# Normalising each attention group on GpSimd instead of VectorE

### What does this kernel compute?

```python
seq = (x @ W_seq).reshape(N, H, DH)              # N 4096, H 16, DH 64
score1 = jnp.einsum('nhd,d->hn', seq, a1)
score2 = jnp.einsum('nhd,d->hn', seq, a2)
scores = jax.nn.leaky_relu(score1[:, :, None] + score2[:, None, :], 0.2)
scores = scores + (1.0 - adj)[None, :, :] * MASK_VAL
attn = jax.nn.softmax(scores, axis=-1)
hidden = jnp.einsum('hij,jhd->ihd', attn, seq).reshape(N, D_IN)
hidden = jax.nn.elu(hidden @ W_out + b_out)
out = _layernorm(x + hidden)
```

### What was edited?

The last three combining steps (product with the reciprocal of the sums, cast to 16 bits, subtraction that leaves the low part) leave VectorE's program. GpSimd does them in the same order, group after group, once VectorE has signalled the scaled reciprocals (`den_step`). The count of VectorE's combining signals falls from 6 to 4 a group. GpSimd also waits until the values made in `vbuf` are used up (`rhs_made`).

```diff
+            def normalise(g):
+
+                pool.wait_ge(s.den_step, 4 + g)
+                nc.gpsimd.tensor_tensor(ev[:, :, 0, 0:DH], ev[:, :, 0, 0:DH],
+                                        den[:, 1, :].unsqueeze(2).to_broadcast([P, BLK, DH]), ALU.mult)\
+                    .then_inc(s.norm_step, 1)
+                pool.wait_ge(s.norm_step, 2 * g + 1)
+                if g > 0:
+                    pool.wait_ge(s.hid_stored, 2 * g * DMA)
+                if g + NB < G:
+                    pool.wait_ge(s.rhs_made, g + NB + 2 if g + NB + 1 < G else G)
+                nc.gpsimd.tensor_copy(hid_part[0], ev[:, :, 0, 0:DH]).then_inc(s.norm_step, 1)
+                pool.wait_ge(s.norm_step, 2 * g + 2)
+                nc.gpsimd.tensor_tensor(hid_part[1], ev[:, :, 0, 0:DH], hid_part[0], ALU.subtract)\
+                    .then_inc(s.hout_made, 1)
+
+            for g in range(G):
+                normalise(g)
...
             def combine(step, g, head, part):
-                at = 6 * g
+                at = 4 * g
...
-                elif step == 5:
-                    dve.wait_ge(s.den_step, 4 + g)
-                    nc.vector.tensor_tensor(ev[:, :, 0, 0:DH], ev[:, :, 0, 0:DH],
-                                            den[:, 1, :].unsqueeze(2).to_broadcast([P, BLK, DH]), ALU.mult)\
-                        .then_inc(s.mix_step, 1)
-                elif step == 6:
-                    dve.wait_ge(s.mix_step, at + 5)
-                    if g > 0:
-                        dve.wait_ge(s.hid_stored, 2 * g * DMA)
-                    nc.vector.tensor_copy(hid_part[0], ev[:, :, 0, 0:DH]).then_inc(s.mix_step, 1)
-                elif step == 7:
-                    dve.wait_ge(s.mix_step, at + 6)
-                    nc.vector.tensor_tensor(hid_part[1], ev[:, :, 0, 0:DH], hid_part[0], ALU.subtract)\
-                        .then_inc(s.hout_made, 1)
...
-                    for n in {10: [0], 11: [1], 12: [2, 3], 13: [4, 5], 14: [6], 15: [7]}.get(q, []):
+                    for n in {10: [0], 11: [1], 12: [2, 3], 13: [4]}.get(q, []):
                         combine(n, *done)
...
-            for n in range(8):
+            for n in range(5):
                 combine(n, G - 1, H - 1, NB - 1)
```

More of the change, by code:

```diff
@@ L193, in build @@
             pos_made neg_made neg_used rhs_step rhs_made v_step bank_ready bank_free
-            mix_step den_step hout_made hid_stored stage_loaded
+            mix_step den_step norm_step hout_made hid_stored stage_loaded
             wo_read wo_step wo_stored wo_loaded b_loaded half_made o_written
```

### What did one profiled run look like?

How to read it: one execution, slowest core, us unless ns; L and a number is a source line. 1 busy time by engine, 2 the same in 40 slices (tenths; PEclk the granted TensorE clock), 3 DMA queues, 4 the chain that set the end, 5 groups by cost and what they waited for, 6 DMA issues and landing times.

```text
span 2704.8 us, 89603 instructions
## 1 busy us (share of the span) xinstructions
PE 2624.5 (97%) x37132; PEld 2250.3 (83%) x37132; DVE 2420.8 (89%) x4504; ACT 2114.5 (78%) x2030; POOL 134.5 (5%) x149
## 2 busy tenths in 40 slices
PE   7999998799999999999999999999999999899998
PEld 3555554799999999999999999999999999744443
DVE  6887777999999999999999999999999998666666
ACT  6666565899999999999999999999999999522222
POOL 2333000300000000000000000000000000000000
PEclk9999999899999999999999999999999999999999
DMA  8776664111111121111111111111111111355554
GB/s 227 185 192 178 142 155 120 37 43 32 36 44 32 36 44 32 36 44 32 37 42 34 36 42 34 36 39 37 36 38 38 37 32 32 103 139 150 159 144 131
DMA packets 319511, 204.42 MB, mean 76 GB/s; under 512 B 280848, under 2 KB 281360, under 8 KB 315280
## 3 DMA queue, kind: packets, MB, share of 16 engines
q1 hardware_dynamic: 298512, 127.21, 19.8%
q0 software_dynamic: 7040, 41.95, 7.7%
q10 hardware_dynamic: 13824, 33.56, 3.2%
HBM read 164.13 MB, written 55.31 MB: 81 GB/s over the span
## 4 chain that ended last, share of the span: by engine, by line
PE 76%; issue 15%; DVE 4%; DMA 2%; POOL 1%; SPq 1%; ACT 1%; DVEq 0%; POOLq 0%; ACTq 0%
PE ps L960 67%; PE ps L894 3%; PE ps L896 3%; PE ps L895 3%; DVE prod L582 1%; PE ps L907 1%; DMA adj_in<-in_adj 1%; DMA a_row<-in_L_gnn_a 1%; DVE xT_lo L566 1%; SPq L311 1%; DVE s L585 0%; DVE row L585 0%; ACT state L485 0%; PE ps L882 0%; POOL rstd L412 0%
## 5 line engine op out<-in xcount | busy, mean ns | idle before, releaser
L485 ACT ACTIVATE state<-s1row,s 128x1024 int8<-128x1024 f32 x1536 | 1617.5, 1138 | 45.4 <-PE ps L960 45.4
L960 PE MATMUL ps<-rhs,state 128*128 128x130 f16 x16384 | 1219.8, 220 | 15.9 <-DVE neg L712 15.9
L960 PE MATMUL ps<-rhs,neg 128*128 128x130 f16 x16384 | 1221.3, 220 | 2.5 <-DVE neg L712 2.5
L960 PEld LDWEIGHTS ps<-rhs,state 128*128 128x128 fp8e4 x16384 | 1003.4, 97 | 16.6 <-issue 16.4
L960 PEld LDWEIGHTS ps<-rhs,neg 128*128 128x128 fp8e4 x16384 | 1003.4, 97 | 2.9 <-issue 2.8
L697 DVE SCALAR_TENSOR_TENSOR state<-state,adjT 128x512 uint32<-128x512 uint32 x1024 | 705.6, 689 | 26.8 <-ACT state L485 24.3
L712 DVE TENSOR_SCALAR neg<-state 128x1024 uint16<-128x1024 uint16 x1024 | 429.1, 424 | 0.1
L684 DVE TENSOR_SCALAR state<-s1row,s 128x1024 uint8<-128x1024 f32 x512 | 384.7, 751 | 0.0
L894 PE MATMUL ps<-w_hi,xT_hi 128*128 128x512 f16 x512 | 195.7, 382 | 17.3 <-DVE xT_lo L566 15.4
L894 PE MATMUL ps<-o_w,hT_hi 128*128 128x512 f16 x512 | 194.7, 380 | 11.8 <-DMA hT_lo<-hid_d 11.8
L510 ACT ACTIVATE ev<-ps 128x1040 f32<-128x1040 f32 x128 | 132.8, 1037 | 88.7 <-PE ps L960 88.7
(11 more groups left out here) (91 smaller groups left out, 1772.4 us busy)
## 6 DMA issues: line engine op xcount, KB each, us to landing
adj_in<-in_adj POOLq DMA_DIRECT2D x32, 1024.0 KB, 10.0
s1row<-s_d SPq DMA_DIRECT2D x63, 512.0 KB, 4.3
xin<-in_x SPq DMA_DIRECT2D x32, 512.0 KB, 9.6
seq_d<-seq_o ACTq DMA_DIRECT2D x64, 256.0 KB, 4.7
hid_d<-vbuf SPq DMA_DIRECT2D x128, 128.0 KB, 2.4
xres<-in_x SPq DMA_DIRECT2D x32, 512.0 KB, 5.0
out<-ybuf ACTq DMA_DIRECT2D x32, 512.0 KB, 5.1
stage<-seq_d SPq DMA_DIRECT2D x60, 256.0 KB, 2.9
```

The lines of the kernel that those rows point to most:

```text
L485: nc.scalar.activation(state[:, slot, jj, :].bitcast(I8), s1row[:, slot_row, :], ACT.Sign, scale=-1.0, bias=ns2[:, head, j:j + 1]).then_in ...
L960: return nc.tensor.matmul(ps[:, k, br * V2:(br + 1) * V2], m[:, sl, jj, k * P:(k + 1) * P].bitcast(F8), rhs[:, par, j, br, :], start=start ...
```

### How fast was the old version?

| what | value |
|---|---|
| time, median of 3 | 2706.98 us (2706.97 to 2708.11) |
| profiled execution, its time / its span | 2706.51 / 2704.8 us |
| TensorE busy (PE) | 2624.5 us, 97% |
| VectorE busy (DVE) | 2420.8 us, 89% |
| ScalarE busy (ACT) | 2114.5 us, 78% |
| GpSimd busy (POOL) | 134.5 us, 5% |
| the chain that ended last | PE 76%, of it L960 67%; issue 15%; DVE 4% |
| GpSimd L389 product, 128x512 f32 | x6, mean 1288 ns |
| GpSimd L394 cast to f16, 128x520 | x6, mean 865 ns |
| GpSimd L396 subtraction to f16, 128x520 | x6, mean 1270 ns |
| store of a group, `hid_d<-vbuf` | x128, 2.4 us from issue to landing |

### Faster or slower?

Run time stayed within half a per cent, up by 0.42%.

The changed kernel took 2719.64 us (median of 6, 2715.46 to 2725.94), the kernel before, beside it, 2707.97 us (median of 6). The ratio is 1.0042 with a 95% interval of 1.0031 to 1.0053: 11.7 us slower.

The account below looks back on a forecast made before the run. TensorE was taken to bound the attention stage; VectorE's loss of 2.0 us less 1.6 relieved gave 0.4 against 0.46 us of slack a group. Small TensorE waits add about 2 us: 2709 us, between 2705 and 2726.

Parts of the forecast that it names:

- the likeliest outcome: Whole kernel: a time within 0.2% of before, chance 0.55, against 0.42 for slower and 0.03 for faster.
- TensorE sets the attention stage: Attention stage, 700 to 2320 us: TensorE busy 1620.00 of 1620.00 us, so relieving VectorE brings no gain; faster given 0.03.
- VectorE is relieved of 1.6 us a group: Each attention group: three instructions of 692, 420 and 684 ns leave VectorE, about 1.6 us after overlaps of some 0.08 us.
- VectorE loses 2.0 us a group to GpSimd: Beside GpSimd's steps, VectorE is held up some 2.0 us a set: 9.8 us lost beside about 4.6 sets, 480 to 500 us.
- The net, 0.4 us: Each attention group: VectorE loses 2.0 us and is relieved of 1.6, so works 0.4 us longer.
- Normalising takes about 4 us and is not late: GpSimd's division in a group: about 4 us with waits, from sums at 1411.1 to ScalarE's evacuation at 1419.46 us.
- VectorE has 0.46 us of slack a group: Attention stage: VectorE idle 25.7 us in about 55.8 groups of 29.05 us, 0.46 us a group.
- 0.03 to 0.05 us: Attention groups: TensorE waits a little in some, 0.03 to 0.05 us a group over 64, adding about 2 us.
- The strongest way to the other side: GpSimd holds VectorE up 2.4 us a group; VectorE needs 0.34 us more than TensorE: about 2729 us. Slower overall given 0.42.
- The tail moves by under 1 us: Tail of the kernel: its time changes by under 1 us.
- +2 us forecast: Whole kernel: TensorE's small waits over 64 groups add about 2 us; forecast 2709 us.

### Why was the prediction right in its range and missed the likeliest outcome?

The main cause: the three GpSimd instructions hold up VectorE's mask instructions by 2.04 us a group, while VectorE is relieved of 1.61 us. It is busy 29.16 us a group instead of 28.73, which is more than fits beside TensorE's 29.04 us, and TensorE waits 0.19 us a group for the last mask. Adding the same GpSimd work without relieving VectorE raised its busy time to 30.75 us and the kernel from 2711.31 to 2817.16 us; keeping all signals and shrinking GpSimd's instructions to one column gave 2710.88 us, no loss that can be told from none (ratio 1.0002, 0.9986 to 1.0018).

Point by point:

- TensorE sets the attention stage, so relief of VectorE can bring no gain. Right. With VectorE at 27.12 us a group (GpSimd's instructions on one column) the time was that of before.
- VectorE is relieved of 1.6 us a group. Right: with GpSimd's instructions on one column it was busy 1.61 us less than before, of which about 0.1 us is a difference between executions.
- VectorE loses 2.0 us a group to GpSimd, read from 20 us of the first groups, in which GpSimd had worked beside it before. Right: 2.04 in the change, 2.02 with the work added. That it came so close has some luck in it: those groups hold a fourth, small GpSimd instruction, a copy of 128x8, which the change doesn't have. The net, 0.4 us, was right as well: 0.43.
- Normalising takes about 4 us and is not late. Right: 3.8 us, with 4.7 us left.
- VectorE has 0.46 us of slack a group. This is the step that failed. It was the mean idle time from 700 to 2320 us, and the stretch ends with groups in which VectorE makes no new values and has more time. In 40 full groups its idle time is 1161.60 - 1149.17 = 12.4 us, 0.31 a group, and not all of that can be used: in the changed kernel, where VectorE is the limit, 0.07 us a group is left idle (1169.28 - 1166.33 = 2.95 us in 40 groups), and with the work added 0.10. So 0.24 us of slack were taken up, against 0.43 us of longer work, and each full group grows by the other 0.19 us. The prediction had put that at 0.03 to 0.05 us.
- The strongest way to the other side was that GpSimd holds VectorE up for 2.4 us a group, for a time of about 2729 us. It was 2.04 us. With the slack as it was, 2.0 us were enough to make the kernel slower.
- The tail moves by under 1 us. The part behind the last evacuation took 355.2 us after 354.1 in the two profiled executions; in the four other kernels that were run it took 354.2 to 356.1 us, so this says nothing against it.
- Hence +2 us forecast, and 11.7 us measured. The mechanism was as forecast, though TensorE waits in every full group and not in some. The time of 2719.64 us lay inside the range of 2705 to 2726 us, but the likeliest case (within 0.2%) was not what came.

On the mechanism, the Trainium skill, page "SBUF — State Buffer", section "Who interferes with whom", says that VectorE and GpSimd share a pair of ports, over which they contend when the VectorE instruction runs in a two-port mode, or when it has two SBUF inputs and the GpSimd instruction reads SBUF, and that "Whoever issues first gets the shared pair for the whole instruction; the other **fully blocks**". The traces agree in part: beside GpSimd's product of 1.42 us a compare took 1.54 us instead of 0.75, and one VectorE instruction was lengthened beside each GpSimd instruction, and ended 0.3 to 0.6 us after it, while the others kept their length. They show the hold-up, not the port, nor in which mode VectorE ran. That whoever starts first wins they do not show: with the subtraction alone on GpSimd two VectorE instructions that started after it kept their lengths of 0.42 and 0.68 us, and only the third was held up.

### What carries over to other kernels?

Before work goes from VectorE to GpSimd, put GpSimd's hold on VectorE into the sum: here 1.61 us of VectorE instructions cost 2.04 us of VectorE's time when GpSimd did them. A short stretch of the same kernel in which both work side by side gave that price well: 2.0 us. Where two engines are nearly even, read the slack over whole groups of the full kind alone and take off the idle time that is left when that engine is the limit; the mean over a stage with lighter groups at its end, with nothing taken off, gave 0.46 us where 0.24 could be used.

### What did the runs show of the hardware that was not expected?

A GpSimd instruction can last far longer than its work, as if it were itself held up by VectorE, which worked on all the while; the traces don't name what it waited for. With GpSimd's three instructions cut from 64 columns to one, its cast of 128x8 took 2408 ns on the mean, while product and subtraction of that size took 585 and 588 ns, and the cast of all 64 columns in the change 952 ns. The subtraction alone on GpSimd took 2475 ns on the mean (1216 in the change). In one group it started at 1154.69 us and lasted 2.48 us, and the compare beside it, started 1.4 us later, took 1.65 us instead of 0.75. So GpSimd's busy time says little: 142.28 us in 40 groups cost nothing in one kernel, 143.41 us cost 2.04 us a group in the other.

VectorE's mask instructions were held up alike, whatever their operation: the compare, the shift of 16-bit values and the two-input instruction on 32-bit values (0.75 to 1.54, 0.42 to 0.83, 0.68 to 1.64 us). With the subtraction alone on GpSimd it was the compare that was hit, 858 ns on the mean for 748.
